# Attention with routed experts on one core: opening weight splits, routing steps and TensorE's table read put in other places

**Profile.** One profiled execution on the slowest core, in us unless ns is written; L12 is line 12 of the kernel. 1 busy time (PEld: TensorE's weight loads), 2 busy tenths in 40 slices (PEclk: granted clock), 3 DMA queues, 4 the chain that ended last, 5 costly groups with the idle time before them and its releaser, 6 DMA issues.

```text
span 302.8 us, 7501 instructions
## 1 busy us (share of the span) xinstructions
PE 277.8 (92%) x2846; PEld 233.7 (77%) x2846; DVE 230.1 (76%) x573; ACT 228.9 (76%) x430; POOL 107.8 (36%) x141
## 2 busy tenths in 40 slices
PE   7889899999999999989999999998888789999960
PEld 7658677878887887868888777876676679999960
DVE  2789976776778779997877999786897705988980
ACT  4599787888798778877877888886866608888860
POOL 7033211312332232363523226535116510655552
PEclk9999999999999999999999999999999999999995
DMA  6869999970000000000000000000001055666500
GB/s 194 227 193 353 303 274 274 277 175 2 2 3 0 2 0 2 3 10 11 11 9 2 0 2 12 9 11 11 1 2 38 19 164 181 204 205 209 185 32 1
DMA packets 31719, 27.37 MB, mean 90 GB/s; under 512 B 1771, under 2 KB 25270, under 8 KB 31684
## 3 DMA queue, kind: packets, MB, share of 16 engines
q1 hardware_dynamic: 29828, 24.48, 29.2%
q0 software_dynamic: 1248, 2.14, 2.2%
q10 hardware_dynamic: 608, 0.28, 0.4%
HBM read 9.46 MB, written 11.78 MB: 70 GB/s over the span
## 4 chain that ended last, share of the span: by engine, by line
PE 57%; DVE 27%; ACT 8%; issue 4%; POOL 2%; POOLq 0%; DVEq 0%; ACTq 0%
DVE p_lo L681 8%; PE ps_scores L1267 7%; PE ps_work L1014 5%; PE ps_scores L1068 5%; PE ps_work L1015 4%; PE ps_work L1016 4%; PE ps_scores L1062 3%; PE ps_work L1009 3%; PE ps_scores L1278 3%; PE ps_proj L1278 3%; ACT p_hi L505 3%; PE ps_ctx L1097 3%; PE ps_ctx L1099 2%; PE ps_ctx L1098 2%; DVE ctxn L674 2%
## 5 line engine op out<-in xcount | busy, mean ns | idle before, releaser
L419 POOL TENSOR_SCALAR_AFFINE_SELECT probs<-probs 128x512 f32<-128x512 f32 x64 | 47.9, 770 | 123.5 <-ACT probs L498 123.5
L498 ACT ACTIVATE probs<-ps_scores,log_factor 128x1024 f32<-128x1024 f32 x64 | 54.2, 899 | 14.3 <-PE ps_scores L1062 14.2
L681 DVE TENSOR_TENSOR p_lo<-probs,p_hi 128x1024 f16<-128x1024 f32 x64 | 59.2, 966 | 5.6 <-ACT p_hi L505 5.2
L505 ACT CAST p_hi<-probs 128x1024 f16<-128x1024 f32 x64 | 50.2, 837 | 2.0 <-POOL probs L419 2.0
L1068 PE MATMUL ps_scores<-w2T 64*128 64x256 f32 x256 | 50.2, 389 | 0.0
L1062 PEld LDWEIGHTS ps_scores<-w2T 64*128 64x128 f32 x256 | 35.5, 186 | 13.1 <-issue 11.6
L1097 PEld LDWEIGHTS ps_ctx<-v_hi,p_hi 128*128 128x128 f16 x384 | 34.7, 98 | 12.5 <-issue 7.4
L483 ACT ACTIVATE w2T<-ps_work,small 128x512 f32<-128x512 f32 x64 | 40.9, 694 | 2.5 <-PE ps_work L1016 2.4
L1062 PE MATMUL ps_scores<-w2T 64*128 64x128 f32 x256 | 42.0, 284 | 0.0
L1097 PE MATMUL ps_ctx<-v_hi,p_hi 128*128 128x65 f16 x384 | 38.4, 195 | 3.6 <-DVE p_lo L681 2.2
L1098 PE MATMUL ps_ctx<-v_lo,p_hi 128*128 128x64 f16 x384 | 38.2, 193 | 0.0
(11 more groups left out here) (194 smaller groups left out, 649.9 us busy)
## 6 DMA issues: line engine op xcount, KB each, us to landing
slots<-fill SPq DMA_DIRECT2D x4, 2244.0 KB, 21.3
w1n<-wb SPq DMA_DIRECT2D x23, 259.0 KB
w2n<-in_L_ffn_w_dram SPq DMA_DIRECT2D x1, 2048.0 KB, 14.9
w2n<-slots SPq DMA_DIRECT2D x19, 66.0 KB, 2.2
x_all<-in_L_attn_states_dram SPq DMA_DIRECT2D x1, 768.0 KB, 7.8
wb<-in_L_attn_Wq_dram SPq DMA_DIRECT2D x2, 256.0 KB, 3.6
wb<-in_L_attn_Wk_dram SPq DMA_DIRECT2D x2, 256.0 KB, 4.0
wb<-in_L_attn_Wv_dram SPq DMA_DIRECT2D x2, 256.0 KB, 4.0
```

Source lines behind the costliest of these rows:

```text
L419: pool.affine_select(out=v, in_=v, compare_op=ALU.is_ge, fill=0.0, base=0, pattern=[[0, 4], [1, P]], channel_multiplier=-1).then_inc(probs ...
L498: act.activation(probs[:, g % 2, cols], ps[:, cols], ACT.Exp, scale=DH ** -0.5, bias=log_factor[:]).then_inc(exp_done, 1)
L505: act.copy(p_hi[:, g % 2, cols], probs[:, g % 2, cols]).then_inc(p_hi_ready, 1)
L681: dve.tensor_tensor(p_lo[:, g % 2, cols], probs[:, g % 2, cols], p_hi[:, g % 2, cols], ALU.subtract).then_inc(probs_ready, 1)
```

**Old kernel.**

| what | value |
|---|---|
| time, median of 3 runs | 305.71 us (305.31 to 305.88) |
| profiled execution, own time | 304.93 us |
| its span | 302.8 us |
| TensorE (PE) busy | 277.8 us (92%) |
| VectorE (DVE) busy | 230.1 us (76%) |
| ScalarE (ACT) busy | 228.9 us (76%) |
| GpSimd (POOL) busy | 107.8 us (36%) |
| chain that ended last: PE, DVE, ACT | 57%, 27%, 8% |
| load of 128 slot rows (66 KB), issue to landing, median | 2.2 us |

**Task.**

```python
def layer(x):
    q, k, v = (tanh(x @ W + b) for W, b in ((Wq, bq), (Wk, bk), (Wv, bv)))    # split into 16 heads
    p = softmax(where(causal, q @ k.T / 8, lowest))
    x = layernorm(x + tanh((p @ v) @ Wo + bo))
    e = argmax(x @ cen.T)                       # one expert for each token
    a = sigmoid((x @ cen.T)[e])
    f = x + relu((layernorm(x) * ln_g[e] + ln_b[e]) @ w1[e].T + b1[e]) @ w2[e].T + b2[e]
    return layernorm(x + a * f + (1 - a) * x)
```

**Change tried.** Three places are changed. In the opening the second halves of Wq and Wk are rounded and split before the loop over the steps, and the output weights take their former place at the end of step 0 (before: end of step 1). In the routing of a block the moments are taken in step 4 with the second half of the residual, the root and the normalised rows follow in step 4, the choice in step 5, the exponential of the gate in step 6, the ranks and the slots in step 7, and the scatter is issued in steps 0 to 3 of the next block; before, these stood up to three steps later. At the end TensorE makes 8 idle products, waits for the table and reads it, and makes 15 more, in place of 31 products before the wait and the read.

```diff
--- before.py
+++ after.py
@@ -60,14 +60,14 @@
                 plan.setdefault(8 * (b - 1) + 1 + h, []).append(("xT", b, h))
             plan.setdefault(8 * (b + 1) + 3 + h, []).append(("attn", b, h))
         plan.setdefault(8 * (b + 1) + 5, []).append(("aff", b, None))
-        plan.setdefault(8 * (b + 1) + (6 if b == blocks - 2 else 8), []).append(("rank", b, None))
+        plan.setdefault(8 * (b + 1) + (6 if b == blocks - 2 else 7), []).append(("rank", b, None))
     return {k: v for k, v in plan.items() if k < 8 * blocks}
 
 
 WORK_BANKS = 2
 WARM_MATMULS = 8
 KEEP_WARM = 6
-KEEP_WARM_ROWS = 31
+KEEP_WARM_ROWS = (8, 15)
 
 
 def attention_moe(nc, x, Wq, bq, Wk, bk, Wv, bv, Wo, bo, cen, ln_g, ln_b, w1, b1, w2, b2, out):
@@ -453,10 +453,10 @@
                     sum_xT(s)
                 if s >= 1 and i == 3:
                     add_attn(s - 1)
-                if s >= 1 and i == (4 if s == BLOCKS - 1 else 5):
+                if s >= 1 and i == 4:
                     root(s - 1)
-                if s >= 2 and 1 <= i <= BLOCK_TILES:
-                    scatter(s - 2, i - 1)
+                if s >= 2 and i < BLOCK_TILES:
+                    scatter(s - 2, i)
             for t in range(BLOCK_TILES):
                 scatter(BLOCKS - 2, t)
             root(BLOCKS - 1)
@@ -536,6 +536,8 @@
             high_weights(2, 0)
             act.wait_ge(small_ready, 1)
             tanh_qk(0)
+            high_weights(0, 1)
+            high_weights(1, 1)
             act.wait_ge(consts_ready, 2)
             for m in value_units(-1):
                 tanh_v(m)
@@ -551,23 +553,20 @@
                 exp_scores(k)
                 if k + 1 < GROUPS:
                     tanh_qk(k + 1)
-                if k == 1:
-                    act.wait_ge(wout_loaded, 16)
-                    act.copy(w_hi[3][:], stage[:, 3 * HD:4 * HD]).then_inc(wout_hi_ready, 1)
                 if k == GROUPS - 1:
                     high_probs(k)
                 if k >= 2:
                     high_ctx(k - 2)
                 if k < GROUPS - 1:
                     high_probs(k)
-                if s >= 1 and i == (6 if s == BLOCKS - 1 else 7):
+                if s >= 1 and i == 6:
                     exp_gate(s - 1)
                 for m in value_units(k):
                     if m < GROUPS:
                         tanh_v(m)
                 if k == 0:
-                    high_weights(0, 1)
-                    high_weights(1, 1)
+                    act.wait_ge(wout_loaded, 16)
+                    act.copy(w_hi[3][:], stage[:, 3 * HD:4 * HD]).then_inc(wout_hi_ready, 1)
             high_ctx(GROUPS - 2)
 
             wbv = wb[:].rearrange("p (e c) -> p e c", e=E)
@@ -722,7 +721,7 @@
                 link(dve.tensor_tensor(y[:, 2 * h:2 * h + 2, :], beside, x_all[:, at:at + 2, :], ALU.add))
                 dve.sem_inc(beside_drained, 1)
                 link(stats_of((2 * h, 2 * h + 1)))
-                if h == 1 and blk == BLOCKS - 2:
+                if h == 1:
                     moments()
 
             def last_residual():
@@ -837,6 +836,8 @@
             dve.wait_ge(bv_loaded, 16)
             split_bv(0)
             low_weights(2, 0)
+            low_weights(0, 1)
+            low_weights(1, 1)
             for m in value_units(-1):
                 split_v(m)
             split_bv(1)
@@ -874,21 +875,16 @@
                     if m < GROUPS:
                         split_v(m)
                 if k == 0:
-                    low_weights(0, 1)
-                    low_weights(1, 1)
-                if k == 1:
                     dve.wait_ge(wout_hi_ready, 1)
                     dve.tensor_tensor(w_lo[3][:], stage[:, 3 * HD:4 * HD], w_hi[3][:], ALU.subtract).then_inc(wout_split, 1)
-                if 1 <= s < BLOCKS - 1 and i == 5:
-                    moments()
-                if s >= 1 and i == (5 if s == BLOCKS - 1 else 6):
+                if s >= 1 and i == 4:
+                    layer_norm_1(s - 1)
+                if s >= 1 and i == 5:
                     choose(s - 1)
                     scale_gate(s - 1)
-                if s >= 1 and i == (6 if s == BLOCKS - 1 else 7):
-                    layer_norm_1(s - 1)
-                if s >= 2 and i == 0:
-                    place(s - 2)
-                    place_slots(s - 2)
+                if 1 <= s < BLOCKS - 1 and i == 7:
+                    place(s - 1)
+                    place_slots(s - 1)
             low_ctx(GROUPS - 2)
             normalise(GROUPS - 1)
             place(BLOCKS - 2)
@@ -1246,10 +1242,14 @@
             last.then_inc(work_filled[b], 1)
             for n in range(9, 16):
                 turn_weights(n)
+
+            def keep_warm(count):
+
+                for n in range(count):
+                    pe.matmul(ps_ctx[:, 0, 0:P], ident[:], ident[:], start=True, stop=True)
+
             pe.wait_ge(scatter_begun, 1)
-            for n in range(KEEP_WARM_ROWS):
-                pe.matmul(ps_ctx[:, 0, 0:P], ident[:], ident[:], start=True, stop=True)
-
+            keep_warm(KEEP_WARM_ROWS[0])
 
             def turn_n(j):
 
@@ -1282,6 +1282,7 @@
             pe.wait_ge(turn_drained, 2 * E)
             pe.wait_ge(table_ready, 1)
             experts = table_row(0, mybir.EngineType.PE, E - 1)
+            keep_warm(KEEP_WARM_ROWS[1])
             for j in range(-1, TILES + 1):
                 if j + 1 < TILES:
                     turn_n(j + 1)
```

**After the run.** Change in run time: -1.6%.

The changed kernel takes 300.42 us (median of 4 runs, 300.02 to 301.77) beside 305.67 us of the kernel before (median of 4 runs, 305.31 to 305.88): 5.25 us less. The ratio is 0.9837 with a 95% interval of 0.9804 to 0.987, or 4.0 to 6.0 us. The profiled execution has a span of 299.0 us in place of 302.8. The forecast had been 303.2 us with a range of 301.9 to 304.9: the direction was right, and the gain was twice the forecast's 2.5 us.

The account below looks back on a forecast made before the run. After its first microseconds the kernel was taken to be paced by TensorE. Terms of -1.2 us (opening), -0.3 us (routing) and -1.0 us (tail) summed to -2.5 us, giving 303.2 us, range 301.9 to 304.9.

Parts of the forecast that it names:

- The opening: Before the loop and steps 0 to 1: most of TensorE's 0.9 us cT_lo and 0.5 us p_lo waits return, about -1.2 us.
- The routing: Routed blocks: earlier moments, root and placing avoid a collision with x's split, against a fuller step 4; -0.3 us.
- The root ahead of the mask: Routed blocks: with moments and root earlier, the root no longer stands before a mask; no size of its own.
- The tail: Before the expert tiles: TensorE ready near 246.5 us, first slot row near 247.2 us decides; about -1.0 us.
- The feared outcome: Middle blocks: step 4's VectorE queue delays the next step's p_lo, 1.9 us each, giving 307.0 us; chance of slower 0.08.

**Why the forecast had the direction right and the size wrong.**

**The main cause.** The change made the kernel 5.25 us faster, and the largest part, 2.12 us with the routing's moves alone, came mostly from VectorE's queue in the two middle blocks. In the kernel before, VectorE's product of slots and choice, 32 elements on each partition, ran beside GpSimd's sum of the two parts of x and took 1.30 us in both blocks, ending 0.06 us behind that sum in the first; apart from it the same product takes 0.18 us. In the first of the blocks the splits of the next block's x and of the context came behind it, then the subtraction that makes the probabilities' remainder (p_lo) ran into GpSimd's next mask and took 2.25 us in place of 1.82, and TensorE's step there took 7.88 us in place of 6.51. That the mask is what stretched p_lo is read from the overlap; no run moved the mask alone. With only GpSimd's sum put one step later, and the routing left as it was, the product took 0.18 us, the step 6.53 us, and the kernel was 1.55 us faster. The Trainium skill's page "SBUF — State Buffer" says, in the section "Who interferes with whom", that a VectorE instruction with two inputs in SBUF contends with a GpSimd instruction that reads SBUF, and that the lock on the ports they share is exclusive. The rows of this product agree: it began 0.04 us behind GpSimd's sum of 1.28 us and took 1.30 us.

**The opening: right, a little small.** Forecast: -1.2 us, since TensorE waited 0.9 us for the context's remainder (cT_lo) and 0.5 us for p_lo, behind a chain that carried the 1.14 us subtraction of the output weights. Measured with the opening's part alone: -1.55 us (interval 1.1 to 2.1), and the first full step fell from 7.30 to 5.78 us. These two waits were the right guide, and both went whole, not for the most part.

**The routing: the step that failed.** Forecast: -0.3 us, from a wait of TensorE of 0.6 us for cT_lo in the first middle block against a longer step 4. Measured with the routing's moves alone: -2.12 us. Both signs were right, but the gain was sized from one line of TensorE's waits. The list had a second wait in the same step, 0.5 us for p_lo, and it was left out. The step's own length had more than both: 7.88 us beside 6.5 in its neighbours. Counted from start to start, and against the same step with GpSimd's sum moved away, TensorE's two stops cost 0.70 us (0.90 in place of 0.20) and 0.68 us (0.90 in place of 0.22); the list counts only from the modelled end of the product before. The chain of waits also named the product as a piece of 1.23 us, seven times what an operation on 32 elements takes elsewhere in the same queue, and this was not followed up:

```profile
128.96 1.23 DVE slot8c L826
```

The price in step 4 was real: 0.43 us in each middle block, where the subtractions that make cT_lo and p_lo stand behind the moments and start some 0.95 us later in the step. And a gain was overlooked: in the last block the normalised rows moved two steps earlier too. Before, 1.72 us of them stood on VectorE ahead of one of the last contexts, and TensorE waited 0.32 us for it; after, two turnings of the context stand 1.19 us apart in place of 1.65.

**The root ahead of the mask: right as a mechanism.** In the kernel before, GpSimd's root (1.67 us) stood ahead of a mask of the probabilities, and VectorE waited 1.26 us behind it. The forecast said that the root would no longer stand before a mask, and gave it no size. With moments and root alone moved, the step that followed the first placing of rows fell from 7.88 to 7.08 us while the product was still stalled at 1.29 us; so part of the excess came from VectorE's queue being late. The share is not separate from the stall's: either one alone takes away much of the same 1.37 us.

**The tail: right in size, wrong in one reason.** Forecast: -1.0 us, with TensorE ready 0.7 us ahead of the first slot row. Measured with the tail alone: -1.05 us; the stretch from the first idle product to the first transpose fell from 7.81 to 7.00 us. The read of the table left a gap of 1.63 us, not the 0.72 us that it had left behind 31 products. So the 15 products ended just about when the rows came (with the tail alone the second transpose still waited 0.21 us for its row), and TensorE was not early. The first transpose followed its own products, not the row as forecast; that the size came out all the same is partly luck.

**The feared outcome** was that step 4's longer queue on VectorE would hold p_lo back by 1.9 us in each middle block and give 307 us. With the routing's moves step 4 lost 0.43 us in each middle block, and no later step there lost more than 0.1 us.

**What to carry to other kernels.**

Compare an instruction with others of its size before sizing a queue. One that takes seven times as long, and ends at the same moment as another engine's instruction, is probably held up by it; moving one of the two shows whether it is. Here the one-step move of GpSimd's sum took 1.6 us off the steps of the trace, and the earlier moments and root 0.7 us. Size a gain by the length of the step beside its neighbours rather than by one line of waits. Do not take the gap that a register read leaves behind many products as its price behind few: here it was 0.72 us behind 31 and 1.63 us behind 8.

**What was not expected of the hardware.**

With only the opening's part of the change made, the profiled execution lost 0.8 us between the last turning of the context and the first idle product (14.36 us beside 13.56), though it did the same work. Its windows there:

```profile
230.00:234.00 4.00, 2.38 (x30) 2.15 (x29) 3.18 (x19) 1.89 (x4) 3.11 (x3) 0.95 0.13 38
234.00:239.50 5.50, 4.68 (x28) 4.41 (x28) 4.17 (x21) 4.33 (x9) 1.55 (x3) 0.72 0.04 14
```

and the same stretches of the kernel before:

```profile
231.70:235.70 4.00, 2.38 (x30) 2.14 (x29) 3.21 (x19) 1.95 (x4) 3.11 (x3) 1.00 0.12 38
235.70:240.43 4.73, 3.26 (x29) 2.81 (x27) 4.21 (x22) 4.24 (x9) 1.61 (x3) 1.00 0.05 16
```

TensorE was busy for 2.38 of 4.00 us in both, while VectorE took the last block's moments and chose its experts; then the granted clock fell to a mean of 0.72, partly at the lower level of 1.2 GHz, in one and stayed at 2.4 GHz in the other. With only the routing's part made the profiled execution showed the same loss (14.37 us), and those of the other five kernels did not. The mean granted clocks of the two executions are 0.982 and 0.983. The loss is not theirs alone: of 26 executions of the kernel before, 8 had a mean granted clock of 0.982 to 0.984 and a median of 306.2 us, and the other 18 had 0.987 to 0.989 and 305.4 us. Why it falls in some executions stays open.

The span with the opening's part alone, 302.5 us, lies only 0.3 us under that of the kernel before, while the median of the times fell by 1.55 us. The clock is one reason; the other is that the expert tiles took 55.20 us in that execution, in place of 54.56.

The clock also bears on the sizes above. Among executions with a mean of 0.986 or more, the three parts alone gain 1.4, 1.8 and 1.0 us, 4.1 in all, as the steps of the traces do. The order of the parts stays as it was.
